# Chosen heads: the place of VectorE's first copy of turned probabilities in a step

## The diff under test

In a step, VectorE's copy of the first head's turned probabilities (of the step before) is put between the maximum of the first head's scores and that of the second head's. Before, it came behind both maxima and behind the taking of a projection. The second head's copy stays where it was. In a step without scores of its own the first copy comes ahead of the taking of a projection.

```diff
                             dve.wait_ge(expd, 2 * now - 1 + j)
                         dve.tensor_reduce(nmax[:, j:j + 1], ps[:, 2 * j:2 * j + 2, :], AX.XY, ALU.max, negate=True)\
                            .then_inc(maxed, 1)
+                        if j == 0 and before is not None:
+                            copy_turned(before, 0)
+                elif before is not None:
+                    copy_turned(before, 0)
                 if z == 0:
                     take(1)
                 elif z - 1 in at_slot:
                     take(at_slot[z - 1])
                 if before is not None:
-                    copy_turned(before, 0)
                     copy_turned(before, 1)
```

## The program it belongs to

```python
Qk = jnp.take_along_axis(Q, idx, axis=1) * g
Kk = jnp.take_along_axis(Kt, idx, axis=1) * g
Vk = jnp.take_along_axis(V, idx, axis=1) * g
scores = jnp.einsum('bksd,bktd->bkst', Qk, Kk) / jnp.sqrt(jnp.float32(dh))
attn = jax.nn.softmax(scores, axis=-1)
out = jnp.einsum('bkst,bktd->bksd', attn, Vk)
out = out.transpose(0, 2, 1, 3).reshape(B, S, K * dh)
return out @ Wo + bo
```

## Baseline

| what | value |
|---|---|
| median of 3 runs | 1618.63 us (1607.94 to 1621.93) |
| profiled execution | 1614.94 us, span 1613.2 us |
| mean granted TensorE clock | 0.92 |
| TensorE busy, whole span | 1384.2 us (86%) |
| VectorE busy, whole span | 1097.4 us (68%) |
| ScalarE busy, whole span | 964.7 us (60%) |
| stretch 588 to 832 us (chosen heads): TensorE busy | 216.72 of 244.00 us |
| the same stretch: VectorE and ScalarE busy | 137.64 and 118.85 us |
| the same stretch: granted clock | 0.99 |

### Its profile

How to read it: one execution, slowest core, us unless ns; L and a number is a source line. 1 busy time by engine, 2 the same in 40 slices (tenths; PEclk the granted TensorE clock), 3 DMA queues, 4 the chain that set the end, 5 groups by cost and what they waited for, 6 DMA issues and landing times. The chain is left out here.

```text
span 1613.2 us, 23787 instructions
## 1 busy us (share of the span) xinstructions
PE 1384.2 (86%) x7959; PEld 784.7 (49%) x7959; DVE 1097.4 (68%) x1952; ACT 964.7 (60%) x1785; POOL 610.8 (38%) x526
## 2 busy tenths in 40 slices
PE   6768889859888849989988379999999999998597
PEld 4334444324444525455546135554555544545496
DVE  1799999589999545555545377776777776771333
ACT  3877776687777335444535346665666666654253
POOL 1288885169888020000003243333333333320263
PEclk8879999969999889999997569998999999998699
DMA  2055552035554010000001566665566655630564
GB/s 60 11 178 182 196 190 84 17 120 197 183 185 154 1 30 1 1 1 1 1 1 71 177 206 190 193 185 168 186 198 184 187 180 172 190 97 1 149 212 148
DMA packets 121861, 197.18 MB, mean 122 GB/s; under 512 B 16180, under 2 KB 91170, under 8 KB 121613
## 3 DMA queue, kind: packets, MB, share of 16 engines
q1 hardware_dynamic: 120077, 192.57, 37.2%
q0 software_dynamic: 1664, 3.09, 0.9%
HBM read 152.93 MB, written 42.30 MB: 121 GB/s over the span
## 5 line engine op out<-in xcount | busy, mean ns | idle before, releaser
L1677 ACT ACTIVATE l_probT<-ps 128x1024 f32<-128x1024 f32 x256 | 260.5, 1020 | 105.6 <-PE ps L1570 104.3
L390 POOL TENSOR_TENSOR m_flat<-m_du,m_brow 128x1024 f32<-128x1024 f32 x128 | 302.3, 2373 | 47.8 <-DVE m_hs L710 44.2
L710 DVE TENSOR_TENSOR_SCAN m_hs<-ps,m_flat 128x1024 f32<-128x1024 f32 x128 | 291.0, 2275 | 0.0
L1480 POOL TENSOR_TENSOR l_band<-l_band,l_rel 128x512 f32<-128x512 f32 x64 | 67.0, 1047 | 346.6 <-DMA l_band<-rel_rows 346.6
L1716 DVE TENSOR_REDUCE l_seen<-ps 128x1 f32<-128x128 f32 (+2 forms) x192 | 119.6, 623 | 105.3 <-PE ps L1541 105.3
L620 ACT ACTIVATE ps<-m_delta,m_rate 128x1024 f32<-128x1024 f32 x128 | 143.2, 1120 | 78.8 <-DVE m_hs L710 78.1
L1718 DVE TENSOR_REDUCE l_seen<-ps 128x1 f32<-128x768 f32 (+2 forms) x192 | 118.5, 617 | 53.4 <-POOL l_band L1485 28.0
L630 ACT ACTIVATE m_turned<-ps,m_c_cols 128x128 f32<-128x128 f32 x512 | 143.9, 362 | 13.6 <-PE ps L481 13.1
L493 PE MATMUL ps<-m_work,ident 128*128 128x512 f32 x256 | 145.7, 651 | 0.0
L1581 PE MATMUL ps<-l_probT,l_vhead 128*32 128x512 f32 x1024 | 138.1, 612 | 5.1 <-ACT l_probT L1677 1.3
L1722 DVE CUSTOM_DVE_ANT_0 l_junk<-ps,l_band 128x384 f32<-128x384 f32 (+1 forms) x256 | 131.6, 514 | 0.0
(11 more groups left out here) (285 smaller groups left out, 2585.0 us busy)
## 6 DMA issues: line engine op xcount, KB each, us to landing
m_brow<-b_rows SPq DMA_DIRECT2D x128, 512.0 KB, 3.7
l_band<-rel_rows SPq DMA_DIRECT2D x64, 768.0 KB, 5.6
rel_rows<-l_rel SPq DMA_DIRECT2D x64, 514.0 KB, 6.2
e_w<-in_w SPq DMA_DIRECT2D x23, 512.0 KB, 4.8
qk_parts<-p_part SPq DMA_DIRECT2D x9, 512.0 KB, 2.7
l_qs<-qk_parts SPq DMA_DIRECT2D x96, 48.0 KB
l_kl<-qk_parts SPq DMA_DIRECT2D x96, 48.0 KB
l_kr<-qk_parts SPq DMA_DIRECT2D x96, 48.0 KB
```

Source lines behind the costliest of these rows:

```text
L390: pool.tensor_tensor(drive[:, g % RING, :], du[:, m, b * SEQ:(b + 1) * SEQ], brow[:, g % RING, :], ALU.mult)\
L710: dve.tensor_tensor_scan(hs[:, g % 3, :], ps[:, pair:pair + 2, :].rearrange("p a t -> p (a t)"), drive[:, g % RING, :], 0.0, ALU.mult, ALU ...
L1677: act.activation(probT[:, t % NPB, :].rearrange("p (c t) -> p c t", t=CH), ps[:, bank:bank + 2, :], ACT.Exp)\
```

## Measured

Change in run time: -1.2%.

The changed kernel takes 1592.80 us (median of 4 runs, 1591.45 to 1599.26); the kernel before takes 1613.29 us beside it (median of 4 runs, 1606.35 to 1621.93). The two medians are 20.5 us apart. The measured ratio is 0.9883, with a 95% interval of 0.985 to 0.9916: 1613.29 x 0.0117 = 18.9 us less, between 13.6 and 24.2. The profiled execution of the changed kernel took 1599.26 us and is the longest of its four.

A forecast was written before the change was run, and what follows sets the result against it. The prediction took TensorE's in-order list, idle before each second turn, as the bound: 18 x 0.95 + 12 x 0.25 = 20 us gained, some 2 us given back, net 18 us less: 1601 us, between 1592 and 1611.

The forecast's parts named there:

- The price: Chosen-head attention: the second exponential comes 0.68 us later; in the few steps without projection and spreading some 2 us come back.
- The strongest way to the other side: Chosen-head attention: the later second exponential holds up the next scores in every step, adding 22 us, to 1640 us.

## Looking back

### Why the prediction was right, and where its sum was off

The main cause is shown. In each step behind the first, TensorE transposes the probabilities of two heads, one turn after the other. Before the second turn it waited for VectorE to empty the PSUM bank of the first, and VectorE did so behind two maxima and, in 18 of the 32 steps, behind a projection's copy as well. In the kernel before, TensorE stood idle 24.3 us in front of the turns of the chosen-head stage; with the copy between the maxima it is 2.4 us, and the stage, from the start of its first scores to that of its last, takes 214.2 us where it took 234.4. Nothing else was changed, and TensorE's work there is the same.

Point by point:

- **Which engine waits for which.** The prediction said that VectorE's copy holds up the second turn, though the trace put most of that wait (15.5 of 24.3 us) down to ScalarE's exponential, which ends by chance at about the same moment. Moving VectorE's copy alone settled it: with the copy behind both maxima but ahead of the projection's copy, the wait was 0.23 us in a step where it had been 1.01, the second turn started at 696.07 while the exponential ran on to 696.69, and the kernel was 14.5 us faster (ratio 0.991, interval 0.9878 to 0.9943).
- **Where the gain lies.** It was forecast as 18 steps with a projection copy on VectorE, 0.95 us each (17.1 us), and 12 steps of 0.25 us (3 us). From the starts of the scores, step by step, and without what the granted clock cost (below), the 18 steps gave 16.8 us and 9 others 2.45 us: 19.3 us where 20 was counted. With the early copy in those 18 steps alone, the stage took 215.9 us, 18.5 us under the kernel before, the 1.6 us of the clock included.
- **The price.** The second exponential becomes 0.7 us later, and the forecast was that it stays in time wherever TensorE has a projection, or the short matmuls that spread the softmax sums, between the second turn and the next scores, with some 2 us given back elsewhere. The mechanism is there and its size was too large: three steps with neither lose 0.24 us each, 0.7 us in all. Here is one of them, first with the change (scores at 772.37 and 778.72, 6.35 us), then before (791.07 and 797.19, 6.12 us):

```profile
772.37 1.99 PE L1006 MATMUL ps<-a_kT,a_qT 64*128 64x512 f32 x8
...
777.37 1.11 ACT L1068 ACTIVATE a_prob<-ps,a_nmax 128x1024 f32<-128x1024 f32 x1 [0.27 <-DVE a_nmax L1133]
...
778.38 0.19 ACT L1068 ACTIVATION_READ_ACCUMULATOR a_prob<-ps,a_nmax 128x1 f32 x1
...
778.72 1.99 PE L1006 MATMUL ps<-a_kT,a_qT 64*128 64x512 f32 x8 [0.44 <-ACT a_prob L1068]
```

```profile
791.07 1.99 PE L1006 MATMUL ps<-a_kT,a_qT 64*128 64x512 f32 x8
...
796.70 0.21 ACT L1068 ACTIVATION_READ_ACCUMULATOR a_prob<-ps,a_nmax 128x1 f32 x1
...
797.19 1.99 PE L1006 MATMUL ps<-a_kT,a_qT 64*128 64x512 f32 x8
```

  The forecast also had every projection's bank freed in time. In two early steps, where no weighting matmuls stand between the turns, it was not: the projections wait 0.69 us each for their bank, and the 0.89 us that each of these steps gains (the granted clock left out) is what remains.

- **The strongest way to the other side.** It was that the later exponential holds up the scores in every step, which would add 22 us. It does not: the second maximum pushed back by a further 0.74 to 0.87 us in 18 steps, with the projection's copy put between the maxima as well, cost 4.1 us of the stage, where paying it in full would have cost 14. That the slack is limited was shown by the copy put ahead of both maxima: the wait for the bank was gone as well (0.9 us), but the stage took 226.4 us, because scores and projections now waited for VectorE's later work.
- **What the sum lacked.** In the kernel before, TensorE waited 2.82 and 2.83 us in two early steps of the stage, and then its granted clock fell to 0.50, its lower level of 1.2 GHz, for about 3 us; a projection and the next scores took 1.6 us longer for it. With the change these waits are 0.97 and 0.98 us, and the clock stays at 1.00; that the shorter waits kept it up is likely but not shown. So 16.8 + 2.45 + 1.6 - 0.7 = 20.2 us, where 18 was forecast. Without the clock it is 18.6, and that this lies so near 18 is in part luck: 0.8 us too much gain and 1.3 us too high a price nearly cancel.
- **The time.** 1601 us was forecast and 1592.8 measured, inside the range of 1592 to 1611 but only 0.8 us above its lower end. The sum accounts for about 2 us of that, and 5 us are the starting point: the forecast went from the median of three runs of the kernel before, 1618.63 us, which became 1613.29 with a fourth. Faster by over 1% was given a chance of 0.56; the measured 1.2% agrees, though its interval, 0.8 to 1.5%, reaches to both sides of 1%.

The order of the copies could be judged from durations because these are steady: the copy of 512 elements from PSUM took 0.68 to 0.69 us before and after, and the maximum over 1024 took 1.22 us. The Trainium skill, in "VectorE: DVE Perf Modes", the section on the TRN2 errata, gives 120 cycles plus the elements, divided by the factor of a faster mode where one applies, at 0.96 GHz for VectorE from PSUM to SBUF: without such a mode an estimate of 0.66 us for the copy, and the trace's 0.68 to 0.69 us is 3 to 5% more.

### What to carry to other kernels

When TensorE waits for a buffer, look at where the instruction that frees it stands in its engine's own list: here a copy of 0.68 us stood behind up to 3.2 us of other work of the same engine (two maxima, 2.36 us, and a projection's copy, 0.87 us), and one place earlier or later in the list decided it (behind the projection: 234.4 us for the stage, ahead of it: 219.8, between the maxima: 214.2, ahead of both: 226.4). Move it so far that it ends before the waiting engine comes free, and no further, since what it passes has an end of its own to meet. Count the gain step by step and by kind of step, from the timeline, and not from the engines' busy shares.

### What the runs showed that was not expected

The clock: the granted clock fell inside the stage although TensorE's longest single wait there was 2.83 us. Timeline of TensorE in the kernel before, and then its windows (length, busy us of PE, PEld, DVE, ACT and POOL, granted clock, DMA):

```profile
605.32 1.09 PE L938 MATMUL ps<-ident,a_prob 128*128 128x128 f32 x8 [2.83 <-ACT a_prob L1068]
606.22 1.90 PE L984 MATMUL ps<-hT,a_w 128*128 128x512 f32 x2
608.05 2.75 PE L1006 MATMUL ps<-a_kT,a_qT 64*128 64x512 f32 x8
```

```profile
604.00:606.00 2.00, 0.68 (x6) 0.71 (x7) 1.19 (x3) 1.32 (x4) 0.79 (x1) 1.00 0.00 0
606.00:607.00 1.00, 1.00 (x5) 0.55 (x4) 0.76 (x2) 0.55 (x1) 0.00 (x0) 0.61 0.00 0
607.00:608.00 1.00, 1.00 (x2) 0.00 (x0) 0.00 (x0) 0.05 (x1) 0.00 (x0) 0.50 0.00 0
608.00:609.00 1.00, 1.00 (x3) 0.51 (x4) 0.00 (x0) 0.78 (x1) 0.00 (x0) 0.50 0.00 0
```

The clock falls when TensorE is already busy again, and is back at 1.00 from 610 us on. Eight score matmuls take 2.75 us where they take 1.99 elsewhere. The same happened in the kernel with the copy ahead of both maxima, behind waits of 2.11, 0.44 and 1.83 us: its scores at 596.34 took 3.68 us. The Trainium skill, in "TensorE: Matmul & The Clock Gate", Part 1, says that the clock gate has two rates, half and full; the 0.50 from 607 to 609 us is the half. The lengths of the waits alone do not tell when it falls: with the copy behind both maxima TensorE waited 2.11 us in each of the first three steps, and the clock stayed at 1.00 throughout the stage. So a removed wait may be worth more than its length, here 1.6 us, but these single executions do not show that the waits caused the fall, nor whether it comes back in other executions.

The rest of the kernel varies more than the stage. The span less the stretch of the scores, in the six profiled executions: 1378.8 us before, 1383.3 with the change, 1375.0 with the copy behind both maxima, 1368.3 ahead of both, 1376.2 with the projection's copy between too, 1381.6 with the early copy in 18 steps alone. Apart from the copies behind the last scores no instruction was changed there, and the mean granted clock of the execution went roughly the other way: 0.917 and 0.916 in the two longest (1383.3 and 1381.6 us), 0.928 in the shortest (1368.3 us). These 15 us nearly match the effect, so single executions could not rank the variants (the one ahead of both maxima was profiled at 1596.43 us and has a median of 1607.01); the stage's own length could.
